# GpSimd's memset of the pooled features waits for the second normalization's shift

### What does this kernel compute?

```python
h = x @ W_in + b_in
for l in range(3):
    msgs = edge_weight[:, None] * h[col]
    pooled = segment_sum(msgs, row, num_segments=3125) + h
    hid = relu(_bn_train(pooled @ W1[l] + b1[l], g1[l], be1[l]))
    rep = hid @ W2[l] + b2[l]
    h = relu(_bn_train(rep, g_out[l], b_out[l]))
```

### What was edited?

GpSimd waits for one semaphore more before its memset: `s_aff`, which VectorE raises when it has written a shift. Its value is 1 after the first normalization and 2 after the second. `s_mm` reaches `G` when the product's last group is done.

```diff
     def zero(self, pool, used):
 
         pool.wait_ge(self.s_mm, self.G)
+        pool.wait_ge(self.s_aff, 2)
         self.pg.nc.gpsimd.memset(used[:], 0.0).then_inc(self.s_zero, 1)
         pool.wait_ge(self.s_zero, 1)
```

### What does the profiler show before the change?

How to read it: one execution, slowest core, us unless ns; L and a number is a source line. 1 busy time by engine, 2 the same in 40 slices (tenths; PEclk the granted TensorE clock), 3 DMA queues, 4 the chain that set the end, 5 groups by cost and what they waited for, 6 DMA issues and landing times. The chain is left out here.

```text
span 2791.1 us, 52462 instructions
## 1 busy us (share of the span) xinstructions
PE 2298.5 (82%) x13931; PEld 2048.3 (73%) x13931; DVE 1289.2 (46%) x3729; ACT 947.4 (34%) x2790; POOL 1267.4 (45%) x1325
## 2 busy tenths in 40 slices
PE   6999869988959766777567775678765999999999
PEld 4899868887858635777457775477663899999988
DVE  8799967876444353343434434334435512110121
ACT  5799978874002241000220000400003323323322
POOL 1477647773004354777337775177770011111051
PEclk9999989999859978999789997889986799999999
DMA  3100023332129833333223333143340579999821
GB/s 83 42 3 4 19 66 104 103 104 58 33 67 333 282 109 110 104 104 105 47 88 104 105 105 77 54 111 104 104 103 3 154 250 330 325 326 328 279 85 59
DMA packets 238318, 347.28 MB, mean 124 GB/s; under 512 B 55463, under 2 KB 187512, under 8 KB 237816
## 3 DMA queue, kind: packets, MB, share of 16 engines
q1 hardware_dynamic: 175366, 195.80, 21.7%
q0 software_dynamic: 59584, 146.82, 19.3%
q10 hardware_dynamic: 3250, 3.20, 0.4%
HBM read 306.68 MB, written 38.59 MB: 124 GB/s over the span
## 5 line engine op out<-in xcount | busy, mean ns | idle before, releaser
L852 POOL DMA_INDIRECT z_or_messages<-h_rows,agg_idx x672 | 638.3, 950 | 317.1 <-issue 190.4
L883 PE MATMUL ps<-z_or_messages 128*128 128x125 f32 x2688 | 381.4, 302 | 195.6 <-DMA z_or_messages<-h_rows,agg_idx 143.0
L883 PEld LDWEIGHTS ps<-z_or_messages 128*128 128x128 f32 x2688 | 360.1, 214 | 218.6 <-issue 148.4
L1533 POOL DMA_INDIRECT moe_room<-h_rows,moe_inverse x112 | 105.6, 943 | 555.7 <-PE ps L1623 391.9
L825 ACT CAST agg_idx<-slots 128x4 int32 (+1 forms) x233 | 45.8, 196 | 896.7 <-PE ps L883 475.6
L910 DVE TENSOR_TENSOR h_features<-h_features,ps 128x250 f32 x336 | 139.2, 414 | 399.7 <-PE ps L883 322.8
L1792 ACT ACTIVATE moe_room<-ps,moe_b 128x128 f32<-128x128 f32 x560 | 163.1, 367 | 364.0 <-PE ps L1635 363.8
L1635 PE MATMUL ps<-moe_room 128*128 128x128 f32 x2240 | 272.9, 277 | 5.8 <-issue 3.5
L1635 PEld LDWEIGHTS ps<-moe_room 128*128 128x128 f32 x2240 | 260.5, 193 | 12.6 <-issue 7.4
L852 POOL DMA_INDIRECT agg_room<-h_rows,agg_idx x224 | 215.2, 961 | 108.6 <-issue 65.2
L1647 PE MATMUL ps<-moe_room 128*128 128x256 f32 x1120 | 260.9, 380 | 0.9 <-issue 0.7
(11 more groups left out here) (317 smaller groups left out, 3577.3 us busy)
## 6 DMA issues: line engine op xcount, KB each, us to landing
moe_room<-in_L_ffn_W1p_dram SPq DMA_DIRECT2D x56, 1024.0 KB, 6.3
moe_room<-in_L_ffn_W2p_dram SPq DMA_DIRECT2D x56, 1024.0 KB, 7.2
moe_room<-in_L_ffn_w_dram SPq DMA_DIRECT2D x112, 256.0 KB, 4.8
expert_out<-moe_room SPq DMA_DIRECT2D x112, 128.0 KB, 5.3
z_or_messages<-h_rows,agg_idx POOLq DMA_INDIRECT x672, 2.8
h_rows<-moe_xn SPq DMA_DIRECT2D x10, 625.0 KB
h_rows<-layer_rows SPq DMA_DIRECT2D x48, 128.0 KB, 1.7
agg_room<-h_rows,agg_idx POOLq DMA_INDIRECT x224
```

Of the source, the lines that this page charges most:

```text
L852: self.pg.nc.gpsimd.indirect_dma_start(self.G[:, k, :], None, self.pg.H, bass.IndirectOffsetOnAxis(ap=self.idx[:, k:k + 1], axis=0)).then_ ...
L883: last = nc.tensor.matmul(out[:, c, :], self.G[:, k, c * 128:(c + 1) * 128], self.S[:, k, :], start=(u == 0), stop=(u == PAIR - 1))
```

### How fast was the old version?

| | before |
|---|---|
| median of 3 runs | 2794.37 us (2791.23 to 2797.12) |
| profiled execution | 2793.18 us, span 2791.1 us |
| busy: TensorE / VectorE / ScalarE / GpSimd | 82% / 46% / 34% / 45% |
| the memset, L2118 | 2 times, 5307 ns each |
| what it had waited for | TensorE's product, L2037 |
| VectorE's L2061, 6 times | 169 / 170 / 3680 ns (least, median, most) |

### Faster or slower?

New time over old: 0.9973, so close to no change.

| | before | after |
|---|---|---|
| median | 2794.66 us (2790.42 to 2805.95, 14 runs) | 2788.62 us (2783.22 to 2792.13, 14 runs) |
| ratio to before | | 0.9973, 95% interval 0.9964 to 0.9982 |
| span of the profiled execution | 2791.1 us | 2786.6 us |
| L2061, first / second layer | 3.68 / 3.68 us | 0.17 / 0.17 us |

The ratio stands for 7.5 us, with an interval of 5.0 to 10.1 us (the ratios times 2794.66); the two medians differ by 6.0 us, which lies inside it. The kernel after has one line more in this place, so the memset is L2119 and the row copy L2127.

A forecast was written before the change was run, and what follows sets the result against it. The prediction took VectorE's small-operation chain in the first two layers' dense stages as critical; removing 3.51 us in both, 7.0 us of 2794.4, gave 2787.4 us, between 2784.0 and 2791.5.

The forecast's parts named there:

- The main cause: Dense stages, first two layers: GpSimd's memset holds VectorE's epsilon addition, 3.68 us against 0.17 us in the final layer.
- The size of the gain: Both layers' dense stages: 3.51 us goes in each, 7.0 us of 2794.4; faster by over 0.2% given 0.66.
- the path without slack: VectorE's small operations up to the second normalization's shift: everything later waits, so the whole gain should reach the end.
- The row copies: Copies after the row product: the first waits at worst 1.6 us for the moved memset, caught up within a few blocks.
- The way to the other side: Row copies: 1.6 us not caught up in either layer, 5.5 us store waits also in the second; 2796.1 us, slower 0.03.
- How long the hold lasts: Epsilon addition on VectorE: held until GpSimd's memset ends, at about 1408.7, taking 3.68 us.

### Why was the prediction right?

**The main cause.** GpSimd's memset of 128x6250 values takes 5.31 us, and one kind of VectorE's instructions, the addition of a constant to a tile in SBUF (TENSOR_SCALAR, 128x2 here), doesn't go through beside it. In the kernel before, this addition came 1.65 us behind the memset's start and so took 3.68 us and not 0.17, at a point where ScalarE's ReLU, TensorE's row product, the stores and the barrier all waited for what is made of it. The change lets the memset start behind it. The addition took 0.17 us in both layers, and the kernel became 0.9973 times as long (0.9964 to 0.9982). That the form of the instruction is what matters was shown with the memset left where it was: with epsilon added from a tile (TENSOR_TENSOR) in place of a constant, the addition took 0.16 us inside the memset and the kernel 0.9967 (0.9954 to 0.9980) of the time before, all of the change's gain with the memset unmoved.

**The size of the gain** was predicted as twice 3.51 us, 7.0 us, a ratio of 0.9975. The ratio measured stands for 7.5 us with 5.0 to 10.1 as its interval, and the median of 2788.62 us lies in the range given, 2784.0 to 2791.5, 1.2 us above the predicted 2787.4. That the time falls by over 0.2% had a chance of 0.66; the interval, 0.18% to 0.36%, leaves just open whether it does. In the traces the chain from the aggregated statistics to the shift became 3.52 us shorter in each layer. That this lies on the path without slack was right as well: the time from the statistics to the next stage's first load fell by 4.44 us in the first layer and 3.24 in the second. The 0.92 us more and the 0.28 less than the chain's 3.52 were not foreseen: in the first layer the row product took 0.26 us less and the last row copy no longer had a store to wait for (26.67 us behind the shift's start before, 25.74 after), in the second the row product took 0.28 us more. That they are small beside the 7.0 us, and of opposite sign, is luck as far as the prediction goes.

**The row copies** were expected to wait up to 1.6 us for the memset in its new place, and to catch up. They were not held at all: in the first layer two fell into the memset and took 0.42 us each, and with the memset done four times over, 21.41 us of it beside the copies, they still took 0.42 us and the kernel's ratio was 0.9969 (0.9958 to 0.9980). This step was too careful, at no cost to the sum, which counted nothing for it. The copies read PSUM, the held addition reads and writes SBUF; no run shows whether that is why.

**The way to the other side** asked for copies that are held and for the first layer's store waits to come up in the second layer too. Neither happened. The waits for the stores in the first layer were 5.5 us before, about 5.0 after (the profile's own sum of 2.8 leaves out one that it puts down to TensorE, whose matmuls for that copy had ended 1.76 us before it) and 5.1 with four memsets, so the change hardly moved them; the second layer's copies waited for no store in either kernel. What varies is whether the last copy of the stage is among those that wait, as it was before (1.30 us) and was not after. That is worth up to 1 us per stage, seen in single profiles; no run isolated it.

**How long the hold lasts** was taken as until the memset's end, and that is what one long instruction does. Cut into ten instructions in the old place, the same memset held the addition for 0.50 us only, until the end of a single piece, and the kernel came to 0.9978 (0.9969 to 0.9987) of the time before. Left out altogether (so that the next layer's sums start from old values), it came to 0.9969 (0.9957 to 0.9981): the memset behind the shift costs nothing that these runs can tell from zero.

The Trainium skill, in "SBUF — State Buffer", section "Who interferes with whom", says that `tensor_scalar` can enter a two-port mode that shares a pair of ports with GpSimd, and that "Whoever issues first gets the shared pair for the whole instruction; the other **fully blocks** (not throttle)". The trace agrees: 3.68 us for the addition, ending with the memset. The same section says that an instruction with two SBUF inputs contends with GpSimd's reads and not with its writes; the 0.16 us of the two-tile addition inside a memset, which only writes, agrees. No run here shows the ports themselves, nor whether the addition ran in that mode.

### What carries over to other kernels?

A tiny VectorE operation that takes microseconds in one place and 0.17 us in another is the sign to look for: compare the least and the most of one line, and see what GpSimd does at its end. The remedies measured here are three: start the long GpSimd instruction behind the last held operation of the chain, give that operation a form that isn't held (two tiles in place of a tile and a constant), or cut the GpSimd instruction into short ones. A memset on GpSimd beside copies out of PSUM, and beside these small two-tile operations, cost nothing that any run shows; GpSimd work that reads was not tried.

### What did the runs show that was not expected?

Moving the product forward didn't spare it TensorE's low clock. Before, the engine had been idle for 8.00 us, the granted clock fell during the idle time, and the row product began at half of full speed (0.50 is 1.2 GHz, 1.00 is 2.4 GHz). A window of the kernel before, first layer (us, TensorE busy and matmuls, granted clock, DMA share, GB/s):

```profile
1411.30:1415.20 3.90, 3.86 (x9) 0.50 0.09 33
```

After, in the first layer, the clock was still full at the end of 4.49 us of idle time, and fell when the product was already running. In the second layer, behind the same 4.49 us, the product began at half speed. Windows of the kernel after, the last one in the second layer:

```profile
1408.00:1409.90 1.90, 0.00 (x0) 1.00 0.00 0
1409.90:1412.00 2.10, 2.03 (x6) 0.66 0.00 0
1412.00:1414.00 2.00, 2.00 (x6) 0.50 0.19 66
1414.00:1416.00 2.00, 2.00 (x11) 1.00 0.25 90
...
1774.60:1776.50 1.90, 1.86 (x4) 0.50 0.03 9
```

The row product took 23.93 and 23.95 us before, 23.67 and 24.23 us after, so the shorter idle time gave TensorE nothing back on the whole. And three of the small operations ran inside the memset at their usual times, although they too read and write SBUF: the aggregation (0.36 us each, in the kernel before as well), and with epsilon added from a tile also the reciprocal (0.17 us) and the addition of two tiles (0.16 us).
